# Expert units of 512 slots whose rows are scatter-added straight into the output

**Profiler page.** The page is one execution under the profiler, slowest core; times in us unless marked ns, Lnnn a source line. Parts: engine busy times, 40 slices in busy tenths (PEclk is TensorE's granted clock), DMA queues, the critical chain, the costliest instruction groups (busy, mean ns, idle before and its releaser), DMA issues.

```text
span 590.7 us, 19030 instructions
## 1 busy us (share of the span) xinstructions
PE 517.6 (88%) x6378; PEld 385.9 (65%) x6378; DVE 428.5 (73%) x1190; ACT 351.0 (59%) x792; POOL 300.8 (51%) x302
## 2 busy tenths in 40 slices
PE   3999996489989999999999999999999997987740
PEld 2554543367767777777777777777777765966530
DVE  3688886899969999998988889889898642222110
ACT  3677774236666766767667676676676684332200
POOL 6598886400006663362362352467777730665562
PEclk9999999569999999999999999999999999999985
DMA  5477775913524336245245245265362343878945
GB/s 182 140 220 211 234 220 142 251 50 81 128 68 82 93 94 165 71 112 162 72 113 158 61 121 157 63 148 132 106 162 63 103 119 96 182 153 190 243 71 155
DMA packets 108636, 79.35 MB, mean 134 GB/s; under 512 B 16173, under 2 KB 103423, under 8 KB 108400
## 3 DMA queue, kind: packets, MB, share of 16 engines
q1 hardware_dynamic: 99888, 74.46, 46.1%
q0 software_dynamic: 8704, 4.32, 5.3%
HBM read 50.71 MB, written 30.08 MB: 137 GB/s over the span
## 4 chain that ended last, share of the span: by engine, by line
PE 54%; DMA 14%; POOL 11%; issue 11%; DVE 3%; SPq 3%; ACT 1%; POOLq 1%; DVEq 0%; ACTq 0%
PE PS L673 14%; DMA sum_rows<-xn,meta_i 10%; PE PS L567 9%; PE PS L612 8%; PE PS L609 6%; POOL shared L1107 5%; PE PS L624 4%; PE PS L569 3%; POOL parts L1110 3%; PE PS L655 2%; PE PS L644 2%; PE PS L621 2%; DVE mx L1009 2%; POOL slot_rows L1170 2%; PE PS L650 1%
## 5 line engine op out<-in xcount | busy, mean ns | idle before, releaser
L1009 DVE TENSOR_REDUCE mx<-PS 128x4 f32<-128x1024 f32 (+7 forms) x256 | 186.1, 751 | 34.1 <-PE PS L569 32.0
L775 ACT ACTIVATE shared<-PS 128x1024 f32<-128x1024 f32 x128 | 131.0, 1023 | 51.3 <-PE PS L612 47.4
L1170 POOL DMA_INDIRECT slot_rows<-stage x128 | 126.8, 990 | 41.2 <-issue 39.1
L567 PE MATMUL PS<-kr,qbd 96*128 96x224 f16 (+6 forms) x896 | 109.1, 222 | 15.1 <-DVE qbd L895 8.5
L673 PE MATMUL PS<-shared,vp 128*32 128x256 f32 (+1 forms) x2048 | 109.8, 332 | 0.2 <-ACT shared L781 0.2
L569 PE MATMUL PS<-kr,qbd 128*128 128x32 f16 x1024 | 107.2, 182 | 0.0
L781 ACT ACTIVATE shared<-PS 128x512 f32<-128x512 f32 x128 | 76.2, 596 | 51.4 <-DVE PS L1002 47.1
L1117 POOL TENSOR_TENSOR shared<-shared,b_all 128x512 f32<-128x512 f32 x16 | 20.6, 1286 | 158.5 <-DMA shared<-x 158.4
L567 PEld LDWEIGHTS PS<-kr,qbd 96*128 96x128 f16 x896 | 80.6, 100 | 18.9 <-DVE qbd L895 8.7
L569 PEld LDWEIGHTS PS<-kr,qbd 128*128 128x128 f16 x1024 | 82.7, 98 | 1.3
L673 PEld LDWEIGHTS PS<-shared,vp 128*32 128x32 f32 x2048 | 53.7, 109 | 38.2 <-issue 8.2
(11 more groups left out here) (106 smaller groups left out, 766.5 us busy)
## 6 DMA issues: line engine op xcount, KB each, us to landing
qk_parts<-parts SPq DMA_DIRECT2D x16, 512.0 KB, 3.3
qb<-qk_parts SPq DMA_DIRECT2D x48, 128.0 KB
kr<-qk_parts SPq DMA_DIRECT2D x48, 128.0 KB
qm<-qk_parts SPq DMA_DIRECT2D x48, 128.0 KB
kp<-qk_parts SPq DMA_DIRECT2D x192, 32.0 KB
stage<-xd SPq DMA_DIRECT2D x16, 268.0 KB
x_in<-x SPq DMA_DIRECT2D x16, 256.0 KB, 3.2
xd<-xn SPq DMA_DIRECT2D x16, 256.0 KB, 3.3
```

The source lines that it names most:

```text
L567: nc.tensor.matmul(view[:, g, 0:CH * i], qbd[b_][0:KR_ROWS, g, i].rearrange("p h q -> p (h q)"), kr[v][0:KR_ROWS, g, b_ * T:b_ * T + CH * ...
L775: nc.scalar.activation(p0[q].rearrange("p h t -> p (h t)"), bank(0, 2), ACT.Exp, scale=SCALE).then_inc(p0_exp, 1)
L1009: nc.vector.reduce_max(mx[:, b_, :, i], view[:, :, 0:CH * (i + 1)], AX).then_inc(mx_done, 1)
L1170: nc.gpsimd.indirect_dma_start(slot_dram, bass.IndirectOffsetOnAxis(ap=stage[v][:].bitcast(I32)[:, t, ROW + c:ROW + c + 1], axis=0), stage ...
```

**Timings so far.**

| what | value |
|---|---|
| median of 3 runs | 592.88 us (591.96 to 595.85) |
| span of the profiled execution | 590.7 us |
| busy over the span: TensorE, VectorE, ScalarE, GpSimd | 88%, 73%, 59%, 51% |
| 502 to 540 us, TensorE / VectorE / ScalarE / GpSimd busy | 33.59 / 8.42 / 13.03 / 23.01 us, DMA 0.77, clock 1.00 |
| 540 to 566 us, the same | 19.67 / 5.10 / 7.46 / 14.79 us, DMA 0.87, clock 1.00 |
| 566 to 580 us, the same | 2.02 / 2.02 / 0.00 / 10.71 us, DMA 0.36, clock 0.73 |
| 580 to 590.7 us, the same | 0.00 / 0.00 / 0.00 / 0.61 us, DMA 0.65, clock 0.50 |

**Reference program.**

```
x = L0_attn_x                                  # (32, 256, 128) f32
xn = layernorm(x)
# attention: qkv, rope, softmax over the causal past, projection
# experts, per group of T = 1024 tokens:
probs = softmax(xg @ w_router)                 # (8, T, 8)
_gate, idx = top_k(probs, 2)
# place of a token in its expert's queue; places >= 64 are dropped
dispatch = one_hot(priority, 64);  combine = probs[..., None] * dispatch
expert_in  = einsum('gth,gtec->gech', xg, dispatch)
h          = gelu(einsum('gech,ehf->gecf', expert_in, wi))      # 128 -> 512
expert_out = einsum('gecf,efh->gech', h, wo)                    # 512 -> 128
out        = einsum('gech,gtec->gth', expert_out, combine)
return x + attention(xn) + out
```

**Change tried.** Each of the 8 experts becomes one unit of 512 slots, with four scatter-adds of 128 rows. The attention results are stored straight into the output, and the scatters add to the output; `sum_rows`, its spare rows and the copies are gone. Empty slots carry a token number above the bound, and the scatter skips rows out of bounds. The second weights are loaded in the unit's own turn, and the four GELUs of a unit take one bank each.

```
-PARTS = 2
-SPU = SLOTS // NE // PARTS // P
-UNITS = NE * PARTS
-DUMP = SPU * P
+SPU = SLOTS // NE // P
+UNITS = NE
...
-        acc_dram = nc.dram_tensor("sum_rows", (NTOK + DUMP, D), F32, kind="Internal").ap()
...
-        acc_v = acc_dram[0:NTOK].rearrange("(n t p) d -> n p t d", t=TP, p=P)
+        out_v = a["out"].rearrange("(n t p) d -> n p t d", t=TP, p=P)
...
-        unit_slots = slot_dram.rearrange("(e f t p) d -> f e p t d", e=NE, f=PARTS, p=P)
+        unit_slots = slot_dram.rearrange("(e t p) d -> e p t d", e=NE, p=P)
...
-            sp.dma_start(acc_dram[NTOK:].rearrange("(t p) d -> p t d", p=P),
-                         zero_tile[:, 0:SPU * D].rearrange("p (t d) -> p t d", d=D)).then_inc(s_dump0, 16)
...
-                    sp.dma_start(pair_of(acc_v, n - 1), x_res[w]).then_inc(sum_stored[w], 16)
+                    sp.dma_start(pair_of(out_v, n - 1), x_res[w]).then_inc(sum_stored[w], 16)
...
-                sp.dma_start(sl[u][:, 0:SPU, 0:ROW], pair_of(unit_slots[part], e)).then_inc(sl_in[u], 16)
+                sp.dma_start(sl[u][:, 0:SPU, 0:ROW], pair_of(unit_slots, i)).then_inc(sl_in[u], 16)
                 if within(i, 2, UNITS):
-                    hold(sp, h_ps, 2 * (i - 1), seen_sp)
-                sp.dma_start(wi[u], pair_of(wi_v, e)).then_inc(wi_in[u], 16)
-                if within(i, 1, UNITS):
-                    load_second(i - 1, 1 - u, (e - 1) % NE if isinstance(e, int) else e - 1)
-
-            def load_second(i, u, e):
-
+                    hold(sp, h_ps, 4 * (i - 1), seen_sp)
+                sp.dma_start(wi[u], pair_of(wi_v, i)).then_inc(wi_in[u], 16)
                 if within(i, 2, UNITS):
                     hold(sp, eo_ps, i - 1, seen_sp)
-                sp.dma_start(wo[u], pair_of(wo_v, e)).then_inc(wo_in[u], 16)
-
-            def copy_rows(part, k):
-
-                if k % (COPIES // SPU) == 0:
-                    for v in range(2):
-                        sp.wait_ge(moe_out[k // (COPIES // SPU)][v], 16 * (NE // 2) * (part + 1))
-                step = NTOK // PARTS // COPIES
-                rows = slice(part * NTOK // PARTS + k * step, part * NTOK // PARTS + (k + 1) * step)
-                sp.dma_start(a["out"][rows], acc_dram[rows]).then_inc(out_stored, 16)
+                sp.dma_start(wo[u], pair_of(wo_v, i)).then_inc(wo_in[u], 16)
...
-            for k in range(COPIES):
-                copy_rows(1, k)
-            sp.wait_ge(out_stored, 16 * COPIES * PARTS)
+            units(sp, load_unit, 2, UNITS)
+            for t in range(SPU):
+                for v in range(2):
+                    sp.wait_ge(moe_out[t][v], 16 * UNITS // 2)
...
-                need(pe, h_done, 2 * (i - 1))
                 for c in range(FF // P):
-                    ins = nc.tensor.matmul(bank(2 * u + c // 2)[:, c % 2 * SPU * P:(c % 2 + 1) * SPU * P], wi[u][:, c, :],
-                                           s_t[u][:, 0:SPU * P], start=True, stop=True)
-                    if c % 2:
-                        ins.then_inc(h_ps, 1)
+                    need(pe, h_done, 4 * (i - 1) + c + 1)
+                    nc.tensor.matmul(bank(c), wi[u][:, c, :], s_t[u][:], start=True, stop=True).then_inc(h_ps, 1)
...
-                for j in range(2):
-                    act.wait_ge(h_ps, 2 * i + j + 1)
-                    need(act, eo_ps, i - 1)
-                    nc.scalar.activation(h_t[u][:, 2 * j:2 * j + 2, 0:SPU * P], bank(2 * u + j).rearrange("p (c t) -> p c t", c=2),
-                                         ACT.Gelu_apprx_tanh).then_inc(h_done, 1)
+                for c in range(FF // P):
+                    act.wait_ge(h_ps, 4 * i + c + 1)
+                    if c == 0:
+                        need(act, eo_ps, i - 1)
+                    nc.scalar.activation(h_t[u][:, c, :], bank(c), ACT.Gelu_apprx_tanh).then_inc(h_done, 1)
...
-                nc.vector.tensor_tensor(meta[u][:, :, 3], slots[:, :, D], const("dump"), ALU.min).then_inc(d_meta, 1)
+                nc.vector.tensor_copy(meta[u][:, :, 3], slots[:, :, D]).then_inc(d_meta, 1)
...
                     nc.gpsimd.indirect_dma_start(
-                        acc_dram, bass.IndirectOffsetOnAxis(ap=meta_i[u][:, t:t + 1], axis=0),
-                        eo[u][:, t, :], None, bounds_check=NTOK + DUMP - 1, oob_is_err=True,
+                        a["out"], bass.IndirectOffsetOnAxis(ap=meta_i[u][:, t:t + 1], axis=0),
+                        eo[u][:, t, :], None, bounds_check=NTOK - 1, oob_is_err=False,
                         compute_op=ALU.add).then_inc(moe_out[t][u], 16)
```

More of the change, by code:

```diff
@@ L61 @@
 XROW = ROW + 2
-COPIES = 4
 EPS = 1e-5
@@ L88, in constants @@
     f["tok"] = rows[:, None] + P * np.arange(TILES)[None, :]
-    f["dump"] = NTOK + rows[:, None] + P * np.arange(DUMP // P)[None, :]
     f["expert"] = np.tile(np.arange(NE * SPU) // SPU, (P, 1))
@@ L159, in units @@
     for i in range(first, min(last, 2)):
[L160 to L166, removed]
+        body(i, i % 2, i // 2)
+    lo, hi = max(first, 2), last
+    if lo < hi:
+        with eng.Fori(0, (hi - lo) // 2) as it:
+            for k in range(2):
+                body(it * 2 + lo + k, k, it + lo // 2)
 def sent_beside(n, u, h):
@@ L264, in attend_and_mix @@
         s_zero = sem("zeroed"); kp_zero = sem("kp_zeroed"); s_vzero = sem("v_zeroed"); s_vones = sem("v_ones")
-        s_fill = sem("slot_fill_set"); s_dump0 = sem("dump_rows_zeroed"); s_slot0 = sem("slot_rows_set")
+        s_fill = sem("slot_fill_set"); s_slot0 = sem("slot_rows_set")
         x_loaded = sem2("x_loaded"); xd_copied = sem2("xd_copied"); parts_stored = sem2("parts_stored")
@@ L292, in attend_and_mix @@
         eo_ps = sem("eo_ps"); eo_done = sem("eo_done"); moe_out = [sem2(f"moe_out{t}_") for t in range(SPU)]
-        sum_stored = sem2("sum_stored"); out_stored = sem("out_stored")
+        sum_stored = sem2("sum_stored")
         x_v = a["x"].rearrange("(n t p) d -> n p t d", t=TP, p=P)
-        acc_v = acc_dram[0:NTOK].rearrange("(n t p) d -> n p t d", t=TP, p=P)
+        out_v = a["out"].rearrange("(n t p) d -> n p t d", t=TP, p=P)
         sl = [stage[i] for i in range(2)]
@@ L453, in attend, with load_unit @@
                     sp.wait_ge(res_done, 2 * n)
-                    sp.dma_start(pair_of(acc_v, n - 1), x_res[w]).then_inc(sum_stored[w], 16)
+                    sp.dma_start(pair_of(out_v, n - 1), x_res[w]).then_inc(sum_stored[w], 16)
             sweep(sp, attend, -1, 5, 11, 16)
-            def load_unit(i, u, h, e, part):
+            def load_unit(i, u, h):
                 if isinstance(i, int) and i == 0:
@@ L677, in _, with unit @@
             sweep(pe, attend, -1, 3, 13, 17)
-            def unit(i, u, h, e, part):
+            def unit(i, u, h):
                 v = 1 - u
@@ L687, in unit @@
                 if within(i, 1, UNITS + 1):
-                    pe.wait_ge(h_done, 2 * i)
+                    pe.wait_ge(h_done, 4 * i)
                     pe.wait_ge(wo_in[v], 16 * (h if u == 0 else h + 1))
@@ L698, in _ @@
             for i in range(UNITS - 2, UNITS + 1):
-                unit(i, i % 2, i // 2, None, None)
+                unit(i, i % 2, i // 2)
         @block.scalar
@@ L804, in slots_kept, with unit @@
                 act.wait_ge(st_ps, i + 1)
-                need(act, h_ps, 2 * (i - 1))
-                nc.scalar.copy(s_t[u][:, 0:SPU * P], bank(6 + u)[:, 0:SPU * P]).then_inc(st_done, 1)
-            def unit(i, u, h, e, part):
+                need(act, h_ps, 4 * (i - 1))
+                nc.scalar.copy(s_t[u][:], bank(6 + u)).then_inc(st_done, 1)
+            def unit(i, u, h):
                 if isinstance(i, int) and i == 1:
@@ L939, in route @@
                     dve.wait_ge(xt_ps, PAIRS)
-                    dve.wait_ge(s_dump0, 16)
                     for i in range(2):
@@ L1048, in _, with gates @@
             sweep(dve, attend, -1, 3, 13, 17)
-            def gates(i, u, h, e):
+            def gates(i, u, h):
                 first = meta[u][:, :, 0]
@@ L1058, in gates @@
                 need(dve, eo_done, i - 1)
-                nc.vector.tensor_tensor(first, slots[:, :, D + 1], const("expert")[:, bass.ds(e * SPU, SPU)],
+                nc.vector.tensor_tensor(first, slots[:, :, D + 1], const("expert")[:, bass.ds(i * SPU, SPU)],
                                         ALU.is_equal).then_inc(d_meta, 1)
                 nc.vector.tensor_tensor(meta[u][:, :, 2], slots[:, :, D + 2], slots[:, :, D + 3], ALU.subtract).then_inc(d_meta, 1)
-                nc.vector.tensor_tensor(meta[u][:, :, 3], slots[:, :, D], const("dump"), ALU.min).then_inc(d_meta, 1)
+                nc.vector.tensor_copy(meta[u][:, :, 3], slots[:, :, D]).then_inc(d_meta, 1)
                 dve.wait_ge(d_meta, 5 * i + 2)
@@ L1077, in gated, with unit @@
                                         meta[u][:, :, 1][:, :, None].to_broadcast([P, SPU, D]), ALU.mult).then_inc(eo_done, 1)
-            def unit(i, u, h, e, part):
-                gates(i, u, h, e)
```

(5 more changed lines are left out.)

**Estimate beforehand.** Scatter turn-around, not an engine's work, was taken to bound the last 89 us. First scatter 508, plus 58.1 for seven units and 5.7 for three issues, 3.4 landing: span near 576, plus 2.2 to the median: 578 us (569 to 587).

**Outcome.** New time over old: 0.975, so faster.

The kernel after takes 579.86 us (median of 4 runs, 579.14 to 581.02) against 594.37 us before (4 runs, one more than above, 591.96 to 596.75): a ratio of 0.975, 95% interval 0.972 to 0.978. The profiled execution spans 577.3 us, 13.4 us less than before.

A forecast was written before the change was run, and what follows sets the result against it.

The forecast's parts named there:

- the turn-around of the scatters: In the last 89 us, 32 scatters start 2.50 us apart, each waiting for one issued two before; four apart should remove the wait.
- VectorE's 51.2 us of waiting for landings: VectorE waits in 14 pieces for scatter landings before renewing the indices; with four scatters per unit this wait should go.
- The pace of a unit: Per 512-slot unit: GpSimd 7.4 to 7.9 us, TensorE 7.5 us, about 1 us added for slots; 8.3 us, seven units 58.1 us.
- The later first scatter: First scatter moves from 501.7 to 508 us, as unit 0 and unit 1's first half are twice as long.
- The end: After the last issue near 571.8 us, landing takes about 3.4 us; the final copy disappears wholly and the span ends near 576.
- The way to the other side: Dropping empty rows by the bound makes GpSimd's scatter dearer, 2.6 us plus 0.4 between: about 607 us; chance of slower 0.05.

**Why the prediction was right.**

The prediction was 578 us (569 to 587), and 579.86 us was measured. The gain has two main causes of about equal size: a scatter-add no longer waits for the landing of one issued only two before it, which is worth 4.8 to 6.4 us (the scatters' time when the short distance is put back into the changed kernel; with the old units it was worth 18.2 us, 77.5 to 59.3), and the final copy is gone, which is worth 5.9 us. In the two profiles: 32 scatters in 64.7 us instead of 77.4 (-12.7 us), a tail of 5.7 us behind the last issue instead of 11.6 (-5.9 us), and the first scatter 5.2 us later. The part of the 12.7 us that is not the distance, some 6.4 us, comes with the larger units even at the short distance (71.1 us, against 77.5 us with the old units), and the later first scatter, which also comes with them, takes most of it back.

- That the turn-around of the scatters bounds the stage, and not an engine: right, and shown. With the short distance put back into the changed kernel, and nothing else, the scatters took 71.1 us instead of 64.7; at most 1.6 us of the difference belong to a stretch of lower granted clock. With the old 256-slot units, the straight scatter and the two units of an expert in turn, so that dependent scatters are four apart, they took 59.3 us and the kernel 569.09 us, although weights were loaded 16 times and the DMA engines were busy for 0.89 of the stretch. That is 10.8 us less than the change itself.
- That VectorE's 51.2 us of waiting for landings was part of it: not borne out as a cause by itself. In that kernel with alternating units VectorE still waited 34.4 us for landings, and the scatters came every 1.91 us. In the kernel before, most of GpSimd's idle time between scatters ended with a landing that it waited for itself (16.1 us); another 6.8 us ended with VectorE's work, some of which had stood behind landings too.
- The pace of a unit, 8.3 us, from 7.4 to 7.9 us for GpSimd, 7.5 us for TensorE and about 1 us for slots: the mechanism was right. Seven units took 59.2 us against 58.1 predicted. While loads go on, TensorE starts a unit every 8.85 us and stands 0.73 to 1.60 us (1.2 us on average) before the transposes, because the slots' load is queued behind the second weights; in the last two units, without loads, GpSimd needs 7.4 us. The sum had 8.3 us for all seven; that it came so close is in part luck, since the units depart from it to either side.
- The later first scatter, 508 us: 506.84 us measured. TensorE's first products of units 0 and 1 take 3.7 us each instead of 2.0, and the last attention product starts at 495.06 instead of 493.57 us.
- The end: 4.2 us from the last issue to the end of the span were put in, 3.4 us of them for the landing, read from the last issue but one to the copy that waits for it; 5.7 us were measured. The landing was right (3.25 us), but another 2.5 us pass between it and the end of the span, where the sum had 0.8. This term was too small by 1.5 us, and the first scatter, 1.2 us early, offset most of that by luck.
- The way to the other side, that skipping empty rows makes a scatter dearer on GpSimd: it does not. An issue takes 1.54 us in both kernels; the 2.6 us that this way was priced at stand in no row.

Neither part of the change does it alone. The straight scatter alone, with the old units, took 586.96 us: the tail fell to 5.8 us, and the scatters stayed at 77.5 us. The larger units alone, with scratch rows and copies kept, took 589.2 us: the scatters took 64.2 us, but all 4 MB had to be copied at the end, in a tail of 15.5 us. So in these kernels the larger units pay only where the copy is gone. That the copies' traffic was free in the kernel before is not shown: beside them ten scatters took 25.1 us, and 23.2 us without them, but the first 17 scatters took 40.1 us there and 42.2 us without, for a reason that stays open.

That a scatter-add has to wait for the earlier one at all is not in question. The Trainium skill, in "DMA: Bandwidth & Descriptors", section "Rules for kernel authors", says that an accumulating transfer reads its destination and writes it later, so that another write to the same bytes in between is lost, and has one wait for the earlier transfer's semaphore; no run here shows a lost sum. The same page of the Trainium skill, in "Anatomy of one DMA — SWDGE (gpsimd) path", gives about 2.0 us plus bytes over 436 GB/s for a transfer of GpSimd's path, which would be 2.15 us for the 64 KB of a scatter (an estimate from that figure of the Trainium skill). The traces put it a good microsecond higher: the scatters here landed 3.2 to 4.3 us after their issue began, by the medians of the kernels, and about 3.2 us after it with no loads left beside them, and GpSimd's own issue takes 1.54 us of that.

**What to carry to other kernels.**

When transfers depend on each other, count how many issues back the one stands that a transfer waits for (its distance): if distance times the issue interval is below the time to landing plus the restart (from a landing to the next issue), the transfers come further apart. Here 2 x 1.85 = 3.7 us fell short of 4.3 us plus 0.7 to 0.9 us for the restart, and still of 3.2 us plus the same; 4 x 1.85 = 7.4 us exceeded both. Distance can also come from the order of the work, without larger pieces: units that touch other rows, set in between, gave it here and lost less of the early start: the first scatter came at 504.2 us, part of it through a lower granted clock, against 501.7 us before and 506.8 us with the larger units. And a long wait in the list need not be the one that sets the pace: VectorE's 34.4 us of waiting cost nothing where the scatters came every 1.91 us. Look for the engine whose next issue stands right behind the wait.

**What was not expected of the hardware.**

The time to landing showed at the short distance and not at the long one: four issues apart, at a median of 4.2 us, scatters ran 1.91 us apart; two issues apart they ran 2.50 us apart at 4.3 us and 2.29 us apart at 3.2 us. An accumulating scatter of 128 rows takes GpSimd 1.54 us whether empty rows are skipped or sent to spare rows, against 0.99 us for the plain scatter into the slot rows. Without loads beside them the scatters of the short distance came closer, but not to 1.85 us: at the end of the kernel before a scatter issued at 569.00 us landed 3.16 us later and the next pair began at 573.02, which is 2.0 us a scatter, since GpSimd took 0.86 us from the landing to the next issue.
